# Two heads of a pair, each contracted in its own 64-row half of the array

**Trace summary.** One profiled execution on the slowest core, in us unless ns is written; L12 is line 12 of the kernel. 1 busy time (PEld: TensorE's weight loads), 2 busy tenths in 40 slices (PEclk: granted clock), 3 DMA queues, 4 the chain that ended last, 5 costly groups with the idle time before them and its releaser, 6 DMA issues.

```text
span 1201.8 us, 17631 instructions; the slowest of 8 cores (1189.1 to 1201.8 us)
## 1 busy us (share of the span) xinstructions
PE 985.6 (82%) x5748; PEld 767.7 (64%) x5748; DVE 967.0 (80%) x3650; ACT 690.0 (57%) x1031; POOL 136.7 (11%) x259
## 2 busy tenths in 40 slices
PE   2789999999999989989889998565655438898996
PEld 2588898998889877767667775323434324555554
DVE  1599998889898877898888889869999678877751
ACT  1488888888788877767767774123222022444443
POOL 0000000000000000122213112114334040000000
PEclk9999999999999999989999999677777558788887
DMA  5000000000000000000000000100000000000000
GB/s 121 16 1 1 1 1 1 1 1 1 1 1 1 1 1 1 1 1 1 2 1 1 1 1 1 18 10 1 1 1 1 0 1 1 1 1 1 1 6 12
DMA packets 21528, 6.53 MB, mean 5 GB/s; under 512 B 16099, under 2 KB 21310, under 8 KB 21438
## 3 DMA queue, kind: packets, MB, share of 16 engines
q1 hardware_dynamic: 20134, 4.31, 1.8%
q10 hardware_dynamic: 1304, 1.11, 0.3%
HBM read 4.89 MB, written 0.52 MB: 5 GB/s over the span
## 4 chain that ended last, share of the span: by engine, by line
PE 43%; DVE 43%; issue 5%; ACT 5%; POOL 1%; SPq 1%; DMA 1%; DVEq 0%; ACTq 0%
PE ps L1411 36%; DVE rings L1052 6%; PE ps L1601 5%; DVE stage L1138 3%; DVE rings L1049 3%; DVE pt_rest L1066 3%; DVE top L1119 3%; DVE sims L1116 2%; DVE stage L1339 2%; DVE best L1136 2%; DVE sims L1095 2%; DVE top L1091 1%; PE ps L1450 1%; ACT pt_high L670 1%; POOL stage L597 1%
## 5 line engine op out<-in xcount | busy, mean ns | idle before, releaser
L1052 DVE CUSTOM_DVE_ANT_0 rings<-rings 114x1025 f32<-114x1025 f32 x144 | 178.5, 1240 | 5.0
L670 ACT ACTIVATE rings<-ps 114x1026 f32<-114x1026 f32 (+1 forms) x146 | 150.2, 1028 | 40.1 <-PE ps L1450 24.2
L761 ACT ACTIVATE rings<-rings,rowmax 114x1025 f32<-114x1025 f32 x144 | 166.0, 1152 | 6.1 <-DVE rowmax L1052 5.9
L1601 PE MATMUL ps<-ident,rings 114*114 114x114 f32 x1296 | 151.2, 262 | 6.2 <-DVE pt_rest L1066 4.0
L1601 PEld LDWEIGHTS ps<-ident,rings 114*114 114x114 f32 x1296 | 135.3, 135 | 29.2 <-issue 19.7
L1411 PE MATMUL ps<-pt_whole,v_whole 114*128 114x342 f32 x432 | 137.2, 453 | 0.0
L858 ACT ACTIVATE big<-ps 114x684 f32<-114x684 f32 (+1 forms) x108 | 75.6, 740 | 102.4 <-PE ps L1411 101.2
L1339 DVE TENSOR_REDUCE stage<-ps 114x1 f32<-114x342 f32 (+1 forms) x216 | 99.2, 508 | 35.6 <-PE ps L1411 35.5
L597 POOL TENSOR_TENSOR stage<-top 114x16 f32<-114x16 f32 (+5 forms) x144 | 41.2, 323 | 670.6 <-DVE top L1099 588.1
L1411 PE MATMUL ps<-k_high,q_parts 128*114 128x342 f32 x432 | 110.9, 366 | 1.6 <-DVE k_rest L1025 1.1
L1066 DVE TENSOR_TENSOR pt_rest<-ps,pt_high 114x1026 fp32r<-114x1026 f32 x72 | 88.3, 1226 | 23.1 <-ACT pt_high L670 22.2
(11 more groups left out here) (259 smaller groups left out, 1855.8 us busy)
## 6 DMA issues: line engine op xcount, KB each, us to landing
base<-in_position_table SPq DMA_DIRECT2D x1, 513.0 KB
w_v<-in_L_attn_Wv ACTq DMA_DIRECT2D x1, 512.0 KB
w_o<-in_L_attn_Wo ACTq DMA_DIRECT2D x1, 512.0 KB
w_q<-in_L_attn_Wq SPq DMA_DIRECT2D x2, 256.0 KB
w_k<-in_L_attn_Wk SPq DMA_DIRECT2D x2, 256.0 KB
routes<-in_L_ffn_W_q SPq DMA_DIRECT2D x2, 256.0 KB
routes<-in_L_ffn_wk SPq DMA_DIRECT2D x24, 8.0 KB, 1.8
routes<-in_L_ffn_wv SPq DMA_DIRECT2D x24, 8.0 KB, 1.8
```

The source lines that it names most:

```text
L670: return nc.scalar.activation(dst, src, ACT.Copy)
L761: nc.scalar.activation(mring[:, u % 3, 0:SEQ], mring[:, u % 3, 0:SEQ], ACT.Exp, bias=rowmax[:, u % UNITS:u % UNITS + 1], scale=-1.0, accum ...
L1052: nc.vector.tensor_tensor_reduce(out=mring[:, s % 3, 0:SEQ], in0=ring[:, s % 3, 0:SEQ], in1=mring[:, s % 3, 0:SEQ], scale=-1.0 / math.sqrt ...
L1601: last = nc.tensor.transpose(ps[0:T, at:at + T], mring[:, u % 3, T * kt:T * (kt + 1)], ident[0:T, 0:T])
```

**Timings so far.**

| what | value |
| --- | --- |
| time, median of 3 | 1204.64 us |
| time of the profiled execution | 1203.92 us |
| its span on the slowest core (core 3) | 1201.8 us |
| the 8 cores | 1189.1 to 1201.8 us |
| TensorE busy | 985.6 us (82%) |
| VectorE busy | 967.0 us (80%) |
| ScalarE busy | 690.0 us (57%) |
| builds of q and k, from the chain of waits | about 990 to 1011 us |
| maxima ahead of the attention | about 1015 to 1029 us |
| the attention's 54 slots | about 1032 to 1188 us |
| starts of three neighbouring groups of value matmuls | 1096.89, 1098.90, 1101.05 us |

**Computes.**

```python
def gqa(x, wq, wk, wv, wo, n_kv):          # 8 heads of 16 dimensions, 1025 tokens
    q = (x @ wq).reshape(B, S, N_HEADS, D_K).transpose(0, 2, 1, 3)
    k = ...                                # k and v repeated to 8 heads
    scores = jnp.einsum('bhqd,bhkd->bhqk', q, k) / jnp.sqrt(jnp.float32(D_K))
    attn = jax.nn.softmax(scores, axis=-1)
    out = jnp.einsum('bhqk,bhkd->bhqd', attn, v)
    ...
    return out @ wo
...
h = h + _L1_ffn_ref(_layernorm(h, axis=-1), ...)   # gqa with the weights that the router selects
```

**Change tried.** q4 takes the place of q_even and q_odd and holds both heads of a pair, as k4 does. Each score matmul reads only the rows of its head from both operands. The two zero fills on GpSimd go; a q build and a shift are one VectorE instruction on 114 rows instead of two on 64 and 50. In the list of max items the two heads of one tile and part now stand next to each other (before: all three parts of one head, then of the other).

```diff
-        return [("max", n, part) for n in units for part in range(NC)]
+        return [("max", n + j, part) for n in units[::2] for part in range(NC) for j in range(2)]
...
-        q_even, o = place("q_even", o, [T, 4, SP], FR)
-        q_odd = nc.alloc_sbuf_tensor_at("q_odd", [T, 4, SP], FR, offset=nc.lookup_mloc(rings).addr)
-        q_head = (q_even, q_odd)
+        q4, o = place("q4", o, [T, 4, SP], FR)
         head_rows = (slice(0, 64), slice(64, T))
...
-            link(nc.gpsimd.memset(mpad[:], 0.0))
-            link(nc.gpsimd.memset(q_even[head_rows[1], :, :].bitcast(FP32), 0.0))
-            nc.gpsimd.memset(q_odd[head_rows[0], :, :].bitcast(FP32), 0.0).then_inc(pads_zero, 1)
+            nc.gpsimd.memset(mpad[:], 0.0).then_inc(pads_zero, 1)
...
-                    for dst, rows in zip(q_head, head_rows) if kind == "q" else [(k4, slice(0, T))]:
-                        last = nc.vector.scalar_tensor_tensor(
-                            dst[rows, g, part], qk_high[rows, "qk".index(kind), part].bitcast(FP32), sign[rows, :],
-                            ps[rows, i % BUILD_BANKS * BANK:i % BUILD_BANKS * BANK + CH], ALU.mult, ALU.add)
-                    last.then_inc(build_read, 1)
+                    nc.vector.scalar_tensor_tensor(
+                        (q4 if kind == "q" else k4)[0:T, g, part], qk_high[0:T, "qk".index(kind), part].bitcast(FP32),
+                        sign[0:T, :], ps[0:T, i % BUILD_BANKS * BANK:i % BUILD_BANKS * BANK + CH],
+                        ALU.mult, ALU.add).then_inc(build_read, 1)
...
-                    for q, rows in zip(q_head, head_rows):
-                        last = nc.vector.tensor_tensor(q[rows, n, part], bank[rows, 0:CH],
-                                                       q[rows, n, part].bitcast(FP32), ALU.add)
-                    last.then_inc(ring_read, 1)
+                    nc.vector.tensor_tensor(q4[:, n, part], bank[0:T, 0:CH], q4[:, n, part].bitcast(FP32),
+                                            ALU.add).then_inc(ring_read, 1)
...
-                    last = mm(bank[0:T, 0:CH], q_head[j][:, g, T * t:T * (t + 1)], k4[0:T, g, CH * c:CH * (c + 1)])
+                    last = mm(bank[0:T, 0:CH], q4[head_rows[j], g, T * t:T * (t + 1)],
+                              k4[head_rows[j], g, CH * c:CH * (c + 1)])
...
-                                last = mm(ps[0:kk, at:at + CH], k4[0:T, g, T * kt:T * kt + kk],
-                                          q_head[j][:, g, CH * c:CH * (c + 1)])
+                                last = mm(ps[0:kk, at:at + CH], k4[head_rows[j], g, T * kt:T * kt + kk],
+                                          q4[head_rows[j], g, CH * c:CH * (c + 1)])
```

**Effect.** Change in run time: +0.8%.

The kernel with the change takes 1214.55 us (median of 10 runs), the kernel before 1204.84 us in the same 10 rounds: ratio 1.008, 95% interval 1.0068 to 1.0091. It became slower by 0.8%. In some executions of either kernel part of the cores are granted a lower clock and the time is 2 to 6% longer; ratios and intervals leave these out. The profiled execution has a span of 1212.5 us on its slowest core, core 1 (the others 1194.5 to 1211.1 us).

A forecast was written before the change was run, and what follows sets the result against it. TensorE was taken to set the attention's pace before, VectorE after. Gains of 18 (slots with maxima), 3 (last slots), 5 (shift) and 3 us (q builds) make 29 us, less 2 us for clock: 1177 us, range 1164 to 1192 us.

The forecast's parts named there:

- TensorE sets the pace of the slots, and the two halves run side by side: Routed attention: eight matmul starts become four, 0.64 us less per slot; 0.4 us taken off each of 45 slots, 18 us.
- the last nine slots: End of the attention, slots without maxima: 0.3 us less each, giving 3 us.
- Less 2 us because a less busy TensorE gets a lower clock: Deduction from the summed gain: TensorE, less busy, is granted a lower clock, costing 2 us.
- VectorE becomes the limit of a slot: Attention slots: three or four maxima of 0.47 to 0.51 us each, so 1.7 to 1.9 us per slot.
- The way to a slower kernel that I named: Attention: halves do not overlap or switching drains the array, clock 0.73; some 15 us more, about 1212 us; slower 0.04.
- The shift is one instruction instead of two, 5 us: Stage borders: one VectorE instruction instead of two saves 12 x 0.52 us, of which about 5 us count.
- Building q, 3 us: q builds: VectorE loses 12 x 0.58 us, but build matmuls of 0.68 us each limit the rest, so 3 us.
- The 36 maxima ahead of the attention stay: Ahead of the attention: these maxima are VectorE's already and stay as they are.
- The zeroing on GpSimd is off the path: The GpSimd zero fills: claimed to be off the path, with no term in the sum.

**Why the prediction was wrong.**

The forecast was 1177 us (1164 to 1192 us), faster with a chance of 0.92; the kernel took 1214.55 us against 1204.84 us. The main cause is TensorE's clock: with each head's score matmul in half of the array, the chip grants 0.51 to 0.66 of full clock in the attention's stages with maxima (1040 to 1165 us, by core) where it granted 0.88 to 0.96. It is shown both ways. The kernel before with nothing but its score matmuls cut to the halves was granted 0.50 on every core and took 1242.33 us. The changed kernel with the score matmuls of the exponentials issued twice, 216 needless matmuls more, was granted 0.89 to 0.95 and took 1184.76 us, a ratio of 0.977 to the kernel before. Step by step:

- "TensorE sets the pace of the slots, and the two halves run side by side": right. Two halves start 0.01 us apart. On a core that held 2.4 GHz for a while, the slots took 1.77 us on average against 2.00 to 2.15 us before, a gain of about 0.3 us where I had 0.4. For the last nine slots, which have no maxima, I had 3 us; on the slowest cores they took 4.7 us less (18.2 and 13.5 us), in part because the clock there was 1.00 and not 0.76.
- "Less 2 us because a less busy TensorE gets a lower clock": the step that failed. I judged the clock by TensorE's busy time, from two stretches: 0.55 granted where it was busy for 8.80 of 25 us, 0.86 where it was busy for 23.03. With the change it was busy for 24.36 of 25 us and was granted 0.50. A low clock fills the busy time by itself, so that share says nothing about the clock to come. Most slots grew to 2.71 to 3.09 us and the attention from 152.3 to 170.2 us on the slowest cores; I had expected about 24 us less. The term is an error of some 40 us.
- "VectorE becomes the limit of a slot": not at the clock that was granted. TensorE was busy for 24.36 of 25 us and VectorE for 14.81. (A maximum took VectorE 0.51 us on average in the kernel before; the 0.47 us that I put beside it stands in none of the rows that I gave for it.)
- The way to a slower kernel that I named had a clock of 0.73, halves that do not overlap or costly switches, and 1212 us. Its time is near by luck, not by that road: the halves overlap, the clock is lower than 0.73, and ordinary slots have no added switches. I gave it 0.04.
- "The shift is one instruction instead of two, 5 us": the slot with the shift went from 6.05 to 4.99 us in spite of the lower clock, and over the five of them 6.5 us went. "Building q, 3 us": 3.9 us (22.63 to 18.69 us). Both were right in kind and somewhat small.
- "The 36 maxima ahead of the attention stay": they took 2.7 us more (19.23 to 21.96 us). Value projections over the whole array stand among them, and at each change between them and the halves TensorE idles for 0.29 us or less; three such rounds went from 3.64 to 4.18 us.
- "The zeroing on GpSimd is off the path": wrong, and in the kernel's favour. Before the change two VectorE instructions of the router, on three numbers each, lasted 3.02 and 3.35 us beside the fills; after it they last 0.22 us each, and the builds begin 5.9 us sooner. With the fills alone put back into the changed kernel, the stretch from the last transposes to the first build matmul was 17.1 us again on all eight cores (11.1 to 11.2 us without them). Its time was 1227.79 us, in rounds in which the kernel before took 1212.24 us and not 1204.84.

The timeline of the kernel before shows that last point, and it could have been read before the prediction. The last two lines are the same two instructions after the change:

```profile
973.04 3.51 POOL L661 MEMSET q_even<- 50x4104 f32 x1
...
973.55 3.02 DVE L1259 TENSOR_SCALAR small<-small 1x3 f32<-1x3 f32 x1
...
976.62 3.51 POOL L662 MEMSET q_odd<- 64x4104 f32 x1
976.79 3.35 DVE L1261 TENSOR_SCALAR small<-small 1x3 f32<-1x3 f32 x1
```

```profile
975.35 0.22 DVE L1255 TENSOR_SCALAR small<-small 1x3 f32<-1x3 f32 x1
...
975.78 0.22 DVE L1257 TENSOR_SCALAR small<-small 1x3 f32<-1x3 f32 x1
```

The Trainium skill, page "SBUF — State Buffer", section "Who interferes with whom", says that a `tensor_scalar` of VectorE in a two-port mode and a GpSimd instruction exclude each other, and that the second of them waits for the whole of the first. The trace agrees in the wait: both VectorE instructions end with the fill. In which mode they ran it does not show.

The order of the maxima and the merged VectorE instructions are not the cause. The new order alone, in the kernel before, gave 1204.43 us (ratio 0.9996), and the halves alone, with the old order and the doubled instructions, gave 1242.33 us at a clock of 0.50 on all cores. Nor are switches of the array's shape: at 1.2 GHz an ordinary slot with eight score matmuls takes 3.85 us in the kernel before and 3.09 us with the change, so at equal clock the halves are the faster ones.

What stays open is what it is about the half-array matmuls that keeps the clock down. The Trainium skill, page "TensorE: Matmul & The Clock Gate", section "What's actually happening", says that the default is the throttled clock and that activity releases it. The doubled half-array matmuls agree with that (0.51 to 0.66 became 0.89 to 0.95). But a needless matmul over the whole array ahead of each pair left the clock at 0.50 on every core, with TensorE busy for 24.39 of 25 us, and the kernel at 1291.29 us. Those matmuls also brought added changes of shape, 0.27 us each at 1.2 GHz. Whether the waits at these changes or the shape of the work kept the clock down was not told apart.

**What to carry to other kernels.**

A change that takes work off TensorE where TensorE sets the pace can lose its gain to the granted clock, as this one did, so the clock of that stretch belongs in the sum as its largest risk, and it can't be read from TensorE's busy share, since at 1.2 GHz the same work fills about twice the time. After such a change read the granted clock by stage and core first; a run with some needless matmuls of the same shape can show whether the clock is the cause, as it did here. A long GpSimd fill has to be looked for in VectorE's timeline, among instructions that are far too long for their size.

**What was not expected of the hardware.**

- Adding 216 needless matmuls to the changed kernel took its time from a ratio of 1.008 to one of 0.977 to the kernel before.
- In the kernel before, the clock fell at each stage's border, where TensorE waits for VectorE, and was back within two slots. With the change it fell ahead of the attention (0.50 from 1000 us on core 1) and, but for some 3 us at 1112 us, stayed there until 1174 us, although TensorE was busy for over 24 of every 25 us from 1040 us on. The kernel before was low ahead of the attention too, and came back at its first slots.
- Cores of one execution differ: 0.66 on cores 0 and 2, 0.51 on 1, 3 and 6, the same program on like data.
- A change between half-array and whole-array matmuls costs about 0.27 us at 1.2 GHz, about as much as one 342-column matmul.
